# Cross attention on eight cores: VectorE's division work is written once ahead of its branch, TensorE's branch moves ahead of its last products, and ScalarE takes two bias additions and an early table

## The chip, the cores and the metric

The kernel runs on all 8 cores of one Trainium2 chip, one batch element on each core; the cores exchange nothing. The metric is the device time of the slowest core in microseconds, as the median of several runs. PE is TensorE, DVE is VectorE, ACT is ScalarE, POOL is GpSimd and SP is SyncE. Each engine has a sequencer, which takes the instructions in order and hands the work to the engine.

## The reference

Per batch element: 512 queries and 512 keys of width 256, 16 heads of 16 channels, all in float32.

```python
Q = query @ Wq.T + bq ; K = key_value @ Wk.T + bk ; V = key_value @ Wv.T + bv   # 16 heads of 16
attn = softmax(Q K^T / sqrt(16))
context = attn @ V
x = context @ W_o.T + b_o + query
return (x - mean(x)) / sqrt(var(x) + 1e-5) * ln_gamma + ln_beta
```

## The kernel before

Everything stays on the chip between one load and one store. The order on each engine is written out by hand, with semaphores between the engines; there is no scheduler.

**Steps.** The heads are taken in 4 groups of 4, the keys in 4 tiles of 128: 16 steps `n`, four for each group. `score(u)` on TensorE makes the scores of one step (two PSUM halves of 1,024 columns, three such slots in turn), ScalarE takes `Exp` of each half into `probs`, and `attend(n)` multiplies `probs` with V and a column block of ones, so that the PSUM bank `pv` of the group collects both the weighted sum and the sum of the weights. The exponent takes no maximum: a bound on the scores is worked out first (`find_peaks`, `find_bound`, `compare_bound`) and written to `bounded`. If it fails, each engine goes into a general path that does everything again with the row maxima; if it holds, as it does for these inputs, the general path is jumped over. So each engine reads `bounded` once (`value_load`) and has an `If(flag == 0)` with the general path in it. The program holds the code of `If` first and that of `Else` behind it.

**The last group.** Its `attend` is cut in two halves of 256 queries: `attend(n, 0)` for steps 12 to 15 and then `attend(n, 1)` for the same steps. The second half may only write its bank when VectorE has read group 2 out of it (`pv_copied`).

**VectorE** divides each group by its sums as it is finished: `turn` (a transpose out of PSUM), `invert`, `divide`, called `normalize_group`; groups 0 and 1 together are turned back (`turn_back`) and split in two rounded parts (`split_context`), which the output products need. `split_x` makes the two parts of the residual, `begin_output` writes a column to the output banks, and `normalize_last` does the last group in halves. `divide_groups` holds all of that in order and stands twice, in the `If` and in the `Else`, behind VectorE's read of the flag and its branch (L729 to L731).

**The end.** For each of four row tiles TensorE adds eight products (`output_first`, `output_last`), ScalarE takes the mean square (`Square` with accumulation), GpSimd the inverse root, and VectorE does `gain` and `scale` and so frees the tile for the store. TensorE's flag and branch come behind its last output product (L389 to L391).

**The start.** The first half of Q0 gets its bias from ScalarE, its second half (`second_half_queries`) and all three parts of K0 (`first_block_keys`) from VectorE.

Of the kernel before, what the change touches and what calls it, by code (L numbers as in the profile page):

```python
# [7 lines left out]
B, S, D, HEADS = 8, 512, 256, 16  # L8
# [3 lines left out]
T = S // P  # L12
# [53 lines left out]
def cross_attention(nc, packed, vectors_in, out):  # L66
    with ExitStack() as stack:
# [161 lines left out]
        def _(pe):  # L229
# [145 lines left out]
                    find_bound()  # L375
            for n in range(7, STEPS - T):
                attend(n)
            for half in range(2):
                for n in range(STEPS - T, STEPS):
                    attend(n, half)  # L380
            pe.wait_ge(x_split, 1)
            pe.wait_ge(centre_ready, 1)
            pe.wait_ge(context_low, 1)
            pe.wait_ge(o_w_split, 1)
            for t in range(T):
                output_first(0, t)
                output_last(0, t)

            pe.wait_ge(bound_known, 1)  # L389
            flag = pe.value_load(bounded[0:1, 0:1])  # L390
            with pe.If(flag == 0):  # L391
                i = 0
                for g in range(GROUPS):
                    for j in range(GROUP):
                        if i == 0:
                            pe.wait_ge(result_ready, T)
# [12 lines left out]
                        pe.wait_ge(row_copied, i + 1)  # L409
                        if j == 0:  # L410
                            pe.wait_ge(pv_copied, DIVIDED + (g if g == GROUPS - 1 else max(g - 1, 0)))
                        for q0, q1 in ((0, HALF), (HALF, S)):
                            for kt in range(T):
                                last = nc.tensor.matmul(
                                    context_bank(g, q0, q1)[LANES * j:LANES * (j + 1)], v_ones[:, kt, GROUP * g + j, :],
                                    row_probsT[:, kt, q0:q1], start=kt == 0, stop=kt == T - 1)
                        last.then_inc(row_used, 1)
                        i += 1
                pe.wait_ge(context_low, 2)
                for t in range(T):  # L420
                    output_first(1, t)
                    output_last(1, t)

        @block.scalar
        def _(act):
            def mean_squares(run):
                for t in range(T):
                    act.wait_ge(y_ready, run * T + t + 1)
                    nc.scalar.activation(squares[:, t], y_eps[t], ACT.Square, scale=D ** -0.5,  # L429
                                         accum_out=var[:, t:t + 1]).then_inc(var_ready, 1)  # L430

            def store(run):
                t0, t1 = STORES[1]
                act.wait_ge(result_ready, run * T + t1)
                act.dma_start(out_rows[:, t0:t1], result[:, t0:t1]).then_inc(stored, 16)


            act.wait_ge(power_ready, 1)
            nc.scalar.activation(spare[:], minus_half[:], ACT.Exp)

            act.wait_ge(qk_bias_loaded, 16)
            act.wait_ge(q_projected[Q0_FIRST], 1)
            nc.scalar.activation(q_rows[:, 0, 0:HALF], q0_banks[0], ACT.Identity,  # L443
                                 bias=qk_bias[:, Q0:Q0 + 1]).then_inc(q_biased[Q0_FIRST], 1)
            for u, (n, half) in enumerate(UNITS):
                if n >= PROBS:
                    act.wait_ge(probs_used, n - PROBS + 1)
                for part in range(2):
                    s = 2 * u + part
                    if n < STEPS - 1:  # L450
                        q0, q1 = (0, S) if half is None else (half * HALF, (half + 1) * HALF)
                        act.wait_ge(scores_ready, s + 1)
                        of = scores[:, (s + 1) % SLOTS, :, 0:q1 - q0]
                        to = probs[:, n % PROBS, 2 * part:2 * part + 2, q0:q1]
                    else:

# [3 lines left out]
                    nc.scalar.activation(to, of, ACT.Exp, scale=SCORE_SCALE).then_inc(probs_ready, 1)  # L460

            act.wait_ge(bound_known, 1)
            flag = act.value_load(bounded[0:1, 0:1])
            with act.If(flag == 0):
                mean_squares(0)
                store(0)
                for i in range(HEADS):
                    act.wait_ge(minus_max_ready, i + 1)
# [3 lines left out]
                mean_squares(1)  # L472
                store(1)
            with act.Else():
                mean_squares(0)
                store(0)

        @block.vector
        def _(dve):
# [3 lines left out]
            def first_block_keys(i):  # L483
# [5 lines left out]
            def second_half_queries():  # L489
                dve.wait_ge(q_projected[Q0_SECOND], 1)  # L490
                add_bias(q_rows[:, 0, HALF:S], q0_banks[1], Q0).then_inc(q_biased[Q0_SECOND], 1)

            def second_block_queries():
                dve.wait_ge(q_projected[Q1_WHOLE], 1)
# [150 lines left out]
            def finish(run):  # L645
                normalize_last(run, 0)
                normalize_last(run, 1)
                layer_norm(run)
# [34 lines left out]
            def layer_norm(run):  # L683
                for t in range(T):
                    gain(run, t)
                    scale(run, t)

            def divide_groups():
                normalize_group(0, 0)
                split_x()  # L690
                begin_output(0, (0, 1))
                begin_output(0, (2, 3))
                normalize_group(0, 1)
                turn_back(0, 0)
                split_context(0)
                normalize_group(0, 2)
                finish(0)

            nc.vector.memset(warm[:], 0.0).then_inc(warm_ready, 1)  # L699
            first_block_keys(K0_FIRST)  # L700
            second_half_queries()
            first_block_keys(K0_SECOND)
            double_queries(1)
            first_block_keys(K0_REST)
            part_queries(1)
            spread_keys(1)
            second_block_queries()
# [17 lines left out]
            centre_matrix()  # L725
            compare_bound()


            dve.wait_ge(bound_known, 1)  # L729
            flag = dve.value_load(bounded[0:1, 0:1])  # L730
            with dve.If(flag == 0):  # L731
                divide_groups()
                i = 0
                for g in range(GROUPS):
                    for _ in range(GROUP):
                        dve.wait_ge(row_scores, i + 1)
                        nc.vector.reduce_max(row_max[:], row_banks, AX.X).then_inc(row_max_ready, 1)
                        dve.wait_ge(row_max_ready, i + 1)
                        nc.vector.tensor_scalar(minus_max[:], row_max[:], -SCORE_SCALE, None, ALU.mult).then_inc(
                            minus_max_ready, 1)  # L740
                        dve.wait_ge(row_turned, i + 1)
                        if i:
                            dve.wait_ge(row_used, i)
                        nc.vector.tensor_copy(row_probsT[:], row_banks).then_inc(row_copied, 1)
                        i += 1
                    if g < GROUPS - 1:
                        normalize_group(1, g)
# [1 line left out]
                        turn_back(1, 0)  # L749
                        split_context(1)  # L750
                begin_output(1, (0, 1, 2, 3))
                finish(1)
            with dve.Else():
                divide_groups()

        @block.gpsimd
        def _(pool):
# [75 lines left out]
```

## Time and profile before

| | us |
|---|---|
| median of 3 runs (65.81 to 66.03) | 65.83 |
| the profiled execution, its own time | 66.46 |
| its span on the slowest core, core 5 | 64.8 |
| spans of the eight cores | 63.1 to 64.8 |
| TensorE busy in the span | 51.8 |
| ScalarE busy | 36.3 |
| VectorE busy | 36.2 |
| GpSimd busy | 3.4 |

The profiled execution took 1.7 us more than its span, and was itself 0.63 us above the median. All trace times are of core 5, counted from the start of its span, where nothing else is said. A float32 product stands in the trace as two products, a rounded one (fp32r) as one. An engine's name with a q behind it is its sequencer.

### The profile page before, as it was taken

The page shows a single profiled execution, that of the slowest core. Times are in us where ns is not written, and L with a number is a line of the kernel's source. Part 1 is how long each engine was busy: PE and PEld are TensorE (multiplying, and loading weights), DVE is VectorE, ACT ScalarE, POOL GpSimd, SP SyncE. Part 2 cuts the span into 40 slices and gives each one's busy share as a digit, 9 for nine tenths or more (in the row PEclk, how much of TensorE's full clock was granted, in tenths as well). Part 3 has the DMA queues.
Part 4 walks back from the last instruction along what each step waited for, and adds up shares of the span by engine and source line. Part 5 has one row for each costly group of instructions (what it writes and reads, how often), then busy time and mean ns, then how long its engine had stood idle before and what let it go on. Part 6 is the DMA issues. An engine that isn't in the chain of part 4 may idle for free.

```text
span 64.8 us, 1252 instructions; the slowest of 8 cores (63.1 to 64.8 us)
## 1 busy us (share of the span) xinstructions
PE 51.8 (80%) x404; PEld 26.1 (40%) x404; DVE 36.2 (56%) x90; ACT 36.3 (56%) x46; POOL 3.4 (5%) x10
## 2 busy tenths in 40 slices
PE   0899989998998889888898888989999399991000
PEld 0327635644445546545123332133333269980000
DVE  2000023679487289877899710069988878278400
ACT  2600205439779999999999999998000001942000
POOL 4200000000000000000000000000000000084000
PEclk9999999999999999999999999999999999999955
DMA  0699998940000000000000000000000000000720
GB/s 0 161 302 183 186 145 142 278 185 0 0 0 0 10 0 5 0 0 0 0 0 5 0 0 5 10 5 5 0 0 0 0 10 0 0 10 18 235 77 9
DMA packets 2011, 3.22 MB, mean 50 GB/s; under 512 B 208, under 2 KB 976, under 8 KB 2000
## 3 DMA queue, kind: packets, MB, share of 16 engines
q1 hardware_dynamic: 1856, 2.96, 19.0%
q10 hardware_dynamic: 144, 0.13, 0.6%
q8 instruction: 5, 0.08, 0.6%
q14 instruction: 6, 0.05, 0.3%
HBM read 2.56 MB, written 0.52 MB: 48 GB/s over the span
## 4 chain that ended last, share of the span: by engine, by line
PE 39%; ACT 20%; DVE 16%; issue 15%; DVEq 2%; POOL 1%; POOLq 0%; ACTq 0%
PE scores L293 19%; ACT probs L460 18%; PE pv L232 8%; PE pv L349 6%; PE pv L311 5%; DVE turned L599 3%; DVE gained L671 2%; ACT L429 2%; DVE x_low L582 2%; DVE x_high L576 2%; DVE context L610 1%; DVE contextT L617 1%; PE scores L332 1%; DVE result L680 1%; POOL rstd L761 1%
## 5 line engine op out<-in xcount | busy, mean ns | idle before, releaser
L460 ACT ACTIVATE probs<-scores 128x1024 f32<-128x1024 f32 (+1 forms) x34 | 31.3, 973 | 6.1 <-PE scores L293 5.4
L311 PE MATMUL pv<-probs,v_ones 128*32 128x512 f32 (+1 forms) x160 | 15.4, 512 | 1.3 <-DVE turned L599 1.3
L232 PE MATMUL pv<-inputs 128*128 128x256 f32 (+1 forms) x40 | 10.0, 380 | 0.0
L232 PEld LDWEIGHTS pv<-inputs 128*128 128x128 f32 x40 | 6.8, 203 | 4.7 <-issue 4.2
L293 PE MATMUL scores<-q_high,k_parts 32*128 32x512 f32 x48 | 6.1, 489 | 2.6 <-ACT probs L460 2.6
L311 PEld LDWEIGHTS pv<-probs,v_ones 128*32 128x32 f32 x160 | 4.6, 109 | 8.8 <-issue 7.9
L481 DVE TENSOR_SCALAR k_rows<-pv,inputs 128x128 f32<-128x128 f32 (+2 forms) x4 | 1.9, 484 | 9.0 <-PE pv L232 9.0
L429 ACT ACT_TABLE_LOAD x1 | 1.3, 1283 | 9.7 <-PE scores L340 9.7
L293 PEld LDWEIGHTS scores<-q_high,k_parts 32*128 32x128 f32 x48 | 2.6, 181 | 9.1 <-issue 9.1
L293 PE MATMUL scores<-q_rows,k_rows 16*128 16x512 f32 (+1 forms) x40 | 4.8, 551 | 0.9 <-ACT probs L460 0.4
L293 PE MATMUL scores<-q_low,k_parts 16*128 16x512 f32 x48 | 5.2, 393 | 0.0
L599 DVE STREAM_TRANSPOSE turned<-pv 128x512 f32<-128x512 f32 (+1 forms) x5 | 3.0, 599 | 3.8 <-PE pv L311 3.7
L349 PE MATMUL pv<-warm 128*128 128x512 bf16 x8 | 3.6, 628 | 1.9 <-DVE warm L699 1.9
L761 POOL TENSOR_TENSOR rstd<-var,minus_half 128x1 f32<-128x1 f32 x4 | 2.2, 548 | 55.6 <-ACT squares L429 55.6
L272 PE MATMUL pv<-inputs 128*128 128x256 f32 x16 | 4.5, 405 | 0.0
L272 PEld LDWEIGHTS pv<-inputs 128*128 128x128 f32 x16 | 2.7, 189 | 1.7 <-issue 1.5
L443 ACT ACTIVATE q_rows<-pv,inputs 128x256 f32<-128x256 f32 x1 | 0.5, 474 | 4.5 <-PE pv L232 4.5
L481 DVE TENSOR_SCALAR q_rows<-pv,inputs 128x256 f32<-128x256 f32 (+1 forms) x2 | 1.2, 616 | 3.0 <-PE pv L232 3.0
L332 PE MATMUL scores<-centre,x_high 128*128 128x256 f32 x8 | 2.7, 364 | 0.0
L293 PEld LDWEIGHTS scores<-q_rows,k_rows 16*128 16x128 f32 x40 | 1.7, 183 | 2.6 <-issue 2.6
L293 PEld LDWEIGHTS scores<-q_low,k_parts 16*128 16x128 f32 x48 | 2.7, 185 | 0.0
L349 PEld LDWEIGHTS pv<-warm 128*128 128x128 bf16 x8 | 1.0, 139 | 3.5 <-issue 3.5
(57 smaller groups left out, 53.4 us busy)
## 6 DMA issues: line engine op xcount, KB each, us to landing
inputs<-packed SPq DMA_DIRECT2D x5, 256.0 KB, 8.4
inputs<-packed SPq DMA_DIRECT2D x1, 388.0 KB, 3.8
inputs<-packed SPq DMA_DIRECT2D x1, 324.0 KB, 7.8
vectors<-vectors_in SPq DMA_DIRECT2D x1, 256.0 KB, 7.7
out<-result SPq DMA_DIRECT2D x1, 256.0 KB, 2.8
inputs<-packed SPq DMA_DIRECT2D x1, 128.0 KB, 7.9
vectors<-vectors_in SPq DMA_DIRECT2D x1, 128.0 KB, 8.7
out<-result ACTq DMA_DIRECT2D x1, 128.0 KB, 2.5
```

What stands on the lines that cost most here:

```text
L232: last = nc.tensor.matmul(bank, w[:, c], source[:, c], start=c == 0, stop=c == C - 1)
L272: last = nc.tensor.matmul(bank, key_tile(t)[:, c], v_w[:, c], start=c == 0, stop=c == C - 1)
L293: last = nc.tensor.matmul(score_bank(u, j)[:, 0:q1 - q0], keys[:, kt * P:(kt + 1) * P], queries[:, q0:q1], start=i == 0, stop=i == terms - 1)
L311: last = nc.tensor.matmul(context_bank(g, q0, q1)[LANES * j:LANES * (j + 1)], v_ones[:, kt, GROUP * g + j, :], probs[:, n % PROBS, j, q0:q ...
L332: nc.tensor.matmul(y_bank[t], part[:, t // 2, c, in_half], centre[:, c], start=c == 0 and part is x_high, stop=False)
L349: nc.tensor.matmul(pv[:, 0, :], warm[:, 0:P], warm[:], start=True, stop=True)
L429: nc.scalar.activation(squares[:, t], y_eps[t], ACT.Square, scale=D ** -0.5, accum_out=var[:, t:t + 1]).then_inc(var_ready, 1)
L460: nc.scalar.activation(to, of, ACT.Exp, scale=SCORE_SCALE).then_inc(probs_ready, 1)
L481: return nc.vector.tensor_scalar(rows, bank, qk_bias[:, n:n + 1], None, ALU.add)
L576: last = nc.vector.tensor_scalar(x_high[:, half, c], xT[half][:, c], qk_bias[:, O_BIAS + c:O_BIAS + c + 1], None, ALU.add)
L599: nc.vector.transpose(turned[:, b0:b1].rearrange("p n r -> p (n r)"), context_bank(g, b0 * LANES, b1 * LANES)).then_inc(pv_copied, 1)
L761: nc.gpsimd.tensor_tensor(rstd[:, t:t + 1], var[:, t:t + 1], minus_half[:], ALU.pow).then_inc(rstd_ready, 1)
```

## The change

On VectorE the code of `divide_groups` and `layer_norm` is no longer in the two arms: it stands once, ahead of the branch. The flag is read between the two halves of `normalize_last`, and the branch is VectorE's last instruction of the ordinary path. The memsets of tiles 2 and 3 move behind the division of group 1. On TensorE the flag and the branch move from the end to the place between the two halves of the last group; what is left (`last_products`) stands in both arms. ScalarE adds the bias to Q0's second half and K0's last 256 columns, each right behind two exponentials, and runs a `Square` on one column first thing in either arm, so that the table of `Square` is asked for there. In the general path, which these inputs do not take, ScalarE also does the negated maximum and the copy of the turned probabilities.

```diff
             for n in range(7, STEPS - T):
                 attend(n)
-            for half in range(2):
+            for n in range(STEPS - T, STEPS):
+                attend(n, 0)
+
+            def last_products():
                 for n in range(STEPS - T, STEPS):
-                    attend(n, half)
-            pe.wait_ge(x_split, 1)
...
-            for t in range(T):
-                output_first(0, t)
-                output_last(0, t)
+                    attend(n, 1)
+                pe.wait_ge(x_split, 1)
...
+                for t in range(T):
+                    output_first(0, t)
+                    output_last(0, t)
+
 
             pe.wait_ge(bound_known, 1)
             flag = pe.value_load(bounded[0:1, 0:1])
             with pe.If(flag == 0):
+                last_products()
                 i = 0
...
+            with pe.Else():
+                last_products()
```

```diff
+            def biased(rows, bank, n):
+                return nc.scalar.activation(rows, bank, ACT.Identity, bias=qk_bias[:, n:n + 1])
...
                     nc.scalar.activation(to, of, ACT.Exp, scale=SCORE_SCALE).then_inc(probs_ready, 1)
+                if u == 0:
+                    act.wait_ge(q_projected[Q0_SECOND], 1)
+                    biased(q_rows[:, 0, HALF:S], q0_banks[1], Q0).then_inc(q_biased[Q0_SECOND], 1)
+                elif u == 1:
+                    act.wait_ge(k_projected[K0_REST], 1)
+                    biased(k_rows[:, 0, K0_SPANS[K0_REST]], k0_banks[K0_REST], K0).then_inc(k_biased[K0_REST], 1)
...
+            def bring_table():
+
+                nc.scalar.activation(spare[:], minus_half[:], ACT.Square)
...
             with act.Else():
-                mean_squares(0)
-                store(0)
+                bring_table()
+                finish(0)
```

```diff
             nc.vector.memset(warm[:], 0.0).then_inc(warm_ready, 1)
             first_block_keys(K0_FIRST)
-            second_half_queries()
             first_block_keys(K0_SECOND)
             double_queries(1)
-            first_block_keys(K0_REST)
             part_queries(1)
...
             compare_bound()
 
-
+            normalize_group(0, 0)
+            split_x()
+            begin_output(0, (0, 1))
+            normalize_group(0, 1)
+            begin_output(0, (2, 3))
+            turn_back(0, 0)
+            split_context(0)
+            normalize_group(0, 2)
+            normalize_last(0, 0)
             dve.wait_ge(bound_known, 1)
             flag = dve.value_load(bounded[0:1, 0:1])
+            normalize_last(0, 1)
+            layer_norm()
             with dve.If(flag == 0):
-                divide_groups()
                 i = 0
...
-                finish(1)
-            with dve.Else():
-                divide_groups()
+                normalize_last(1, 0)
+                normalize_last(1, 1)
+                layer_norm_again()
```

TensorE, at the last step of the first half of the last group; before, the second half and the outputs follow without a branch:

```order
L311 MATMUL pv<-probs,v_ones 32x256 [waits probs_ready]
L311 MATMUL pv<-probs,v_ones 32x256 x3
L311 MATMUL pv<-probs,v_ones 32x256 [waits probs_ready,pv_copied]
L311 MATMUL pv<-probs,v_ones 32x256 x3
L311 MATMUL pv<-probs,v_ones 32x256 [waits probs_ready]
```

TensorE at the same place of the changed program (`last_products` of the `If` arm follows directly, the same rows in the `Else` arm stand behind the whole general path):

```order
L311 MATMUL pv<-probs,v_ones 32x256 [waits probs_ready]
L311 MATMUL pv<-probs,v_ones 32x256 x3
L394 TENSOR_LOAD bounded [waits bound_known]
L395 COMPARE_AND_BRANCH
L311 MATMUL pv<-probs,v_ones 32x256 [waits probs_ready,pv_copied]
L311 MATMUL pv<-probs,v_ones 32x256 x3
```

The flag and the branch now stand in front of 4 steps of products and all output products, which were ahead of them.

VectorE behind the bound, before:

```order
L563 TENSOR_SCALAR bounded<-score_bound 1x1 [waits bound_found]
L730 TENSOR_LOAD bounded [waits bound_known]
L731 COMPARE_AND_BRANCH
L599 STREAM_TRANSPOSE turned<-pv 128x512 [waits probs_used]
L605 RECIPROCAL recip<-turned 128x16 [waits pv_copied]
```

VectorE at the same place of the changed program:

```order
L587 TENSOR_SCALAR bounded<-score_bound 1x1 [waits bound_found]
L623 STREAM_TRANSPOSE turned<-pv 128x512 [waits probs_used]
L629 RECIPROCAL recip<-turned 128x16 [waits pv_copied]
L634 TENSOR_TENSOR context<-turned,recip 128x16x16 [waits recip_ready]
L600 TENSOR_SCALAR x_high<-inputs 128x256 x4
```

The branch is gone from between the bound and the first transpose; it now stands behind the last `scale`.

## Rows read from the trace of the kernel before

**Rows 1.** Chain that ended last: start us, duration us, what

```profile
39.35 0.07 DVEq L731
39.42 2.93 issue
...
54.83 1.23 ACT L429
...
60.46 0.48 DVE result L680
```

**Rows 2.** Timeline of PE (start us, us, line, operation, [idle before <-releaser])

```profile
43.01 7.08 PE L311 MATMUL pv<-probs,v_ones 128*32 128x512 f32 x80
51.37 1.93 PE L311 MATMUL pv<-probs,v_ones 128*32 128x256 f32 x32 [1.28 <-DVE turned L599]
...
57.94 0.59 PE L340 MATMUL scores<-o_w_centred,contextT 128*128 128x256 f32 x2
```

**Rows 3.** Timeline of DVE: the transposes of groups 0, 1 and 2

```profile
42.43 0.72 DVE L599 STREAM_TRANSPOSE turned<-pv 128x512 f32<-128x512 f32 x1 [3.74 <-PE pv L311]
...
46.86 0.71 DVE L599 STREAM_TRANSPOSE turned<-pv 128x512 f32<-128x512 f32 x1
...
50.51 0.71 DVE L599 STREAM_TRANSPOSE turned<-pv 128x512 f32<-128x512 f32 x1
```

**Rows 4.** PE's sequencer by line: ns min/median/max, first to last start; last row core 7

```profile
L302 PEldq EVENT_SEMAPHORE  x1: 51/51/51, 48.6 to 48.6; - x1
L389 PEldq EVENT_SEMAPHORE  x1: 51/51/51, 55.9 to 55.9; - x1
L391 PEldq COMPARE_BRANCH  x1: 3742/3742/3742, 56.5 to 56.5; - x1
L391 PEldq COMPARE_BRANCH  x1: 3382/3382/3382, 56.1 to 56.1; - x1
```

**Rows 5.** Page, DMA queues: kind, packets, MB, share

```profile
q8 instruction: 5, 0.08, 0.6%
```

**Rows 6.** Windows: us, busy (x) of PE, PEld, DVE, ACT, POOL; clock, DMA share, GB/s

```profile
40.30:41.00 0.70, 0.67 (x9) 0.33 (x9) 0.00 (x0) 0.70 (x1) 0.00 (x0) 1.00 0.05 12
42.90:43.50 0.60, 0.60 (x12) 0.20 (x12) 0.50 (x2) 0.49 (x2) 0.00 (x0) 1.00 0.05 14
51.40:53.30 1.90, 1.90 (x33) 1.13 (x33) 1.48 (x5) 0.00 (x0) 0.00 (x0) 1.00 0.03 9
57.50:58.85 1.35, 1.03 (x8) 0.63 (x6) 1.18 (x3) 0.57 (x3) 0.86 (x2) 1.00 0.06 12
41.20:52.50 11.30, 9.75 (x120) 3.70 (x116) 8.93 (x25) 3.84 (x4) 0.00 (x0) 1.00 0.01 3
```

**Rows 7.** Windows of core 1 behind its last product, columns as in group 6

```profile
57.30:58.50 1.20, 0.00 (x0) 0.00 (x0) 1.03 (x3) 0.48 (x2) 0.49 (x2) 1.00 0.03 7
59.50:60.50 1.00, 0.00 (x0) 0.00 (x0) 0.21 (x1) 0.00 (x0) 0.00 (x0) 0.55 0.48 150
```

**Rows 8.** Chain: PE's first products, and 256-column projections at the start and later

```profile
1.88 3.57 PE pv L349 x8
5.45 1.71 PE pv L232 x4
...
9.52 1.71 PE pv L232 x8
```

**Rows 9.** Timeline of POOL at the last row tile

```profile
59.25 0.55 POOL L761 TENSOR_TENSOR rstd<-var,minus_half 128x1 f32<-128x1 f32 x1 [0.71 <-ACT squares L429]
```

**Rows 10.** Timeline of ACT and DVE at the start

```profile
7.26 0.47 ACT L443 ACTIVATE q_rows<-pv,inputs 128x256 f32<-128x256 f32 x1 [4.51 <-PE pv L232]
9.60 1.09 ACT L460 ACTIVATE probs<-scores 128x512 f32<-128x512 f32 x2 [1.87 <-PE scores L293]
10.69 0.48 DVE L481 TENSOR_SCALAR q_rows<-pv,inputs 128x256 f32<-128x256 f32 x1 [2.14 <-PE pv L232]
14.36 1.94 ACT L460 ACTIVATE probs<-scores 128x1024 f32<-128x1024 f32 x2 [1.06 <-PE scores L293]
```

More of the change, by code:

```diff
@@ L377, in _ @@
                 attend(n)
-            for half in range(2):
+            for n in range(STEPS - T, STEPS):
+                attend(n, 0)
+            def last_products():
                 for n in range(STEPS - T, STEPS):
-                    attend(n, half)
-            pe.wait_ge(x_split, 1)
-            pe.wait_ge(centre_ready, 1)
-            pe.wait_ge(context_low, 1)
-            pe.wait_ge(o_w_split, 1)
-            for t in range(T):
-                output_first(0, t)
-                output_last(0, t)
+                    attend(n, 1)
+                pe.wait_ge(x_split, 1)
+                pe.wait_ge(centre_ready, 1)
+                pe.wait_ge(context_low, 1)
+                pe.wait_ge(o_w_split, 1)
+                for t in range(T):
+                    output_first(0, t)
+                    output_last(0, t)
             pe.wait_ge(bound_known, 1)
@@ L441, in _ @@
             act.wait_ge(qk_bias_loaded, 16)
+            def biased(rows, bank, n):
+                return nc.scalar.activation(rows, bank, ACT.Identity, bias=qk_bias[:, n:n + 1])
             act.wait_ge(q_projected[Q0_FIRST], 1)
-            nc.scalar.activation(q_rows[:, 0, 0:HALF], q0_banks[0], ACT.Identity,
-                                 bias=qk_bias[:, Q0:Q0 + 1]).then_inc(q_biased[Q0_FIRST], 1)
+            biased(q_rows[:, 0, 0:HALF], q0_banks[0], Q0).then_inc(q_biased[Q0_FIRST], 1)
             for u, (n, half) in enumerate(UNITS):
@@ L460, in _, with finish @@
                     nc.scalar.activation(to, of, ACT.Exp, scale=SCORE_SCALE).then_inc(probs_ready, 1)
+                if u == 0:
[4 more added lines that the diff above has]
+                    biased(k_rows[:, 0, K0_SPANS[K0_REST]], k0_banks[K0_REST], K0).then_inc(k_biased[K0_REST], 1)
+            def finish(run):
+                mean_squares(run)
+                store(run)
+            def bring_table():
+                nc.scalar.activation(spare[:], minus_half[:], ACT.Square)
             act.wait_ge(bound_known, 1)
@@ L464, in _ @@
             with act.If(flag == 0):
-                mean_squares(0)
-                store(0)
+                bring_table()
+                finish(0)
                 for i in range(HEADS):
+                    act.wait_ge(row_max_ready, i + 1)
+                    nc.scalar.activation(minus_max[:], row_max[:], ACT.Identity, scale=-SCORE_SCALE).then_inc(minus_max_ready, 1)
                     act.wait_ge(minus_max_ready, i + 1)
@@ L471, in _ @@
                                              bias=minus_max[:, t:t + 1]).then_inc(row_probs_ready, 1)
-                mean_squares(1)
-                store(1)
+                    act.wait_ge(row_turned, i + 1)
+                    if i:
+                        act.wait_ge(row_used, i)
+                    nc.scalar.activation(row_probsT[:], row_banks, ACT.Identity).then_inc(row_copied, 1)
+                finish(1)
             with act.Else():
-                mean_squares(0)
-                store(0)
+                bring_table()
+                finish(0)
         @block.vector
@@ L487, in first_block_keys @@
                 add_bias(k_rows[:, 0, K0_SPANS[i]], k0_banks[i], K0).then_inc(k_biased[i], 1)
-            def second_half_queries():
-                dve.wait_ge(q_projected[Q0_SECOND], 1)
-                add_bias(q_rows[:, 0, HALF:S], q0_banks[1], Q0).then_inc(q_biased[Q0_SECOND], 1)
             def second_block_queries():
@@ L643, in begin_output @@
                     nc.vector.memset(y_eps[t][:, D:D + 1], (LN_EPS * D) ** 0.5).then_inc(y_begun, 1)
[L645 to L648, printed above, removed]
             def centre_weights():
@@ L681, in scale, with layer_norm, layer_norm_again @@
                                                ALU.add).then_inc(result_ready, 1)
-            def layer_norm(run):
+            def layer_norm():
                 for t in range(T):
[L685 to L697, printed above, removed]
+                    gain(0, t)
+                    scale(0, t)
+            def layer_norm_again():
+                dve.wait_ge(var_ready, 2 * T)
+                for t in range(T):
+                    nc.vector.tensor_tensor(gained[:, t], y_bank[t], gamma, ALU.mult).then_inc(gained_ready, 1)
+                dve.wait_ge(gained_ready, 2 * T)
+                dve.wait_ge(rstd_ready, 2 * T)
+                dve.wait_ge(stored, 16 * len(STORES))
+                for t in range(T):
+                    nc.vector.scalar_tensor_tensor(result[:, t], gained[:, t], rstd[:, t:t + 1], beta, ALU.mult,
+                                                   ALU.add).then_inc(result_ready, 1)
             nc.vector.memset(warm[:], 0.0).then_inc(warm_ready, 1)
             first_block_keys(K0_FIRST)
-            second_half_queries()
             first_block_keys(K0_SECOND)
             double_queries(1)
-            first_block_keys(K0_REST)
             part_queries(1)
@@ L737, in _ @@
                         nc.vector.reduce_max(row_max[:], row_banks, AX.X).then_inc(row_max_ready, 1)
[L738 to L744, printed above, removed]
                         i += 1
```

## The prediction, made before the changed kernel ran

> **What bounds the kernel now.** I read the chain first. Up to 45 us it alternates between ScalarE's exponentials and the scores, and nothing in the change shortens that. Behind it the chain goes through VectorE. VectorE branches at 39.35 us and then does nothing for 2.93 us [rows 1]; its first transpose has stood idle for 3.74 us, though the products that it names were long done [rows 3]. So VectorE is late with every group after it. That reaches TensorE once: the first half of the last group ends at 43.01 + 7.08 = 50.09 us and the second starts at 51.37, 1.28 us idle, released by the transpose of group 2 [rows 2]. From 51.37 to the last product's end, 57.94 + 0.59 = 58.53, TensorE runs without a gap (7.16 us), then the last row tile passes through ScalarE, GpSimd and VectorE to 60.46 + 0.48 = 60.94 [rows 1, 2]. The table load of `Square` (1.23 us) sits in the chain at 54.83, and makes VectorE's four `gain` and `scale` pairs late [rows 1].
>
> TensorE's sequencer runs ahead of its array. It is at the first wait of the second half at 48.6 us, 1.5 us before the array has finished the first half, and at the flag's wait at 55.9. The branch starts at 56.5 and holds the sequencer for 3.742 us on this core, 3.382 on core 7 [rows 4]. At the end of the program nobody waits for that.
>
> **VectorE's branch goes last: gain up to 1.28 us.** The first transpose now starts at 42.43 - 3.74 = 38.7. Its group and `split_x` took 46.86 - 42.43 = 4.43 us [rows 3], so they end at 43.1. Group 1 waits for `attend(7)`: 80 recorded products in 7.08 us are 64 of 512 columns' worth, eight of which (one step) take 0.88 us, so two steps end at 44.8 [rows 2]. From group 1's transpose to group 2's took 50.51 - 46.86 = 3.65 us [rows 3]: group 2 is read from 48.45 and free at 49.2, before the array has ended the first half at 50.09. The 1.28 us wait is gone. The new branch at the end lies beside the store, which takes from 60.94 to the span's end at 64.8; the hold of 3 to 3.7 us, if there is one, fits. The flag's read between the halves falls into VectorE's new slack. Cost 0.
>
> **ScalarE's two bias additions: 0.** ScalarE takes 0.47 us for 256 columns, VectorE 0.48. VectorE began Q0's second half at 10.69, just when ScalarE's two exponentials ended (9.60 + 1.09) [rows 10]; K0's rest comes in the 1.06 us gap that ScalarE has before 14.36 [rows 10]. Without that cover it would be at most 2 x 0.47.
>
> **The early table: gain 0.56 us.** The load moves to ScalarE's idle time behind the exponentials. The last tile then goes by its own pace: inverse root 59.25 to 59.80, `scale` 0.1 later at 59.90 in place of 60.46 [rows 1, 9]. TensorE's 58.53 is not moved by it, so the rest of the 1.23 us buys nothing.
>
> **TensorE's branch moves to the middle: loss.** The sequencer comes to the branch at 48.6 plus the flag's 0.6 (55.9 to 56.5), 49.25 [rows 4]. A hold of 3.74 ends at 53.0, two waits and the first load later (0.27) the second half starts at 53.25, where it was 51.37: +1.9 us; with 3.38, +1.5.
>
> What is the hold? Traffic of 12 GB/s comes 1 us behind either branch (VectorE's in 40.3 to 41.0, TensorE's in 57.5 to 58.85), while the data queues rest [rows 6]. I read it as the fetch of the code that is jumped to. The target in the changed program lies beyond the general path again, even further away.
> The Trainium skill says so in "Runtime: NRT & Kernel Launch", Instruction fetch mechanics: a taken branch to a page that isn't held waits for a DMA of that page. The trace agrees with 3.742 us.
> Against it stands "Advanced Engine Details and Errata", Control Flow Timing, also in the Trainium skill, with about 108 ns for a compare-and-branch; by it the sum would be 64.0, the fourth rival below.
>
> **A second fetch: loss.** VectorE's code came in twice: at 40.3, and at 42.9 right after it resumed [rows 6]. A read on TensorE's queue is 0.08 MB / 5 = 16 KB [rows 5]; between the read at 41.2 and the next, early in 51.4 to 53.3, it ran 120 products, 116 loads and some 20 waits, 256 instructions [rows 6]. So code comes in blocks of 256, and the next block is asked for only after resuming. Counting the changed program (a float32 product is four instructions, a rounded one two, a wait one), the branch is number 749, the target 2810, and blocks end at about 800 + 256k: the target is 35 to 51 instructions ahead of its block's end, while `last_products` has about 150. That is two steps of products, perhaps a part of the third. The rest waits for the next block: asked 0.7 us after resuming (42.35 to 42.9, rounded up), about 1 us of transfer, and as long behind the transfer as at the first branch (39.35 + 0.07 + 2.93 - 41.0 = 1.35): 53.0 + 3.1 = 56.1. Then 1.5 steps (0.7 us) and the outputs (58.53 - 53.30 = 5.2) remain: TensorE ends at 62.1, without this wait at 53.25 + 7.16 = 60.4. Bounds: 0, if the next block is there in time, and 2.3, if only two steps run first. I take 1.7, as the sum gives.
>
> **The clock: loss.** Core 1's last product is over before 57.3, and its granted clock is halfway down within 59.5 to 60.5: 1.00, then 0.50, 1.2 GHz [rows 7]. Idle stretches of 3.2 and some 1.7 us in the middle are of that size; today's is 1.28, at 1.00. At the start four products of 256 columns took 1.71 us, as long as eight later: half the pace, for at least 5.3 us from the first product at 1.9 to 7.2 [rows 8]. If the low level covers as much behind the gap, it costs half of it, 2.65 us; the other end is 0. I take 1.5, a little over the middle, since the slowest of eight cores counts.
> The Trainium skill, "TensorE: Matmul & The Clock Gate", HAM oscillation, has the same mechanism: waits between bursts of products lower the clock, and the next burst runs slow. No row of this kernel has such a gap in the middle.
>
> **The sum.** +1.9 (hold) +1.7 (second fetch) +1.5 (clock) -0.56 (table) = +4.5 us. The 1.28 us of VectorE's branch is inside the first term, since the hold replaces that wait. The profiled execution would go from 66.46 to 71.0 and its span from 64.8 to 69.3; on the median, 65.83 + 4.5 = 70.3.
>
> **The rivals.**
> 1. The hold and the clock, but no second wait: +1.9 + 1.5 - 0.56 = +2.8, 68.7. For it: no row shows a wait for a following block, and the block count is mine. Against: VectorE's second read came after it had resumed.
> 2. The hold and the second wait, but the clock stays: +3.0, 68.9. For it: the 1.28 us gap left it at 1.00. Against: the new gaps are longer than core 1's 2.3 us.
> 3. The hold alone: +1.3, 67.2.
> 4. Faster: the hold is short here. The second half would start at 50.1, and the change brings 1.28 + 0.56 = 1.8 us: 64.0. It decides by the hold: 49.25 + hold + 0.27 breaks even at 51.37 + 0.56, which is 2.4 us. For it: TensorE's 3.742 us stands at the program's end, and a part of it might be the wait for its products up to 58.53. Against: core 7 and core 5 differ by 0.36 us with the same products behind the branch, VectorE had 3.0 us with nothing in flight, and in both cases traffic begins 1 us after the branch.
> 5. The changes don't act: the branch hold just fills the old gap and the table gains nothing; within 0.5%. Only with a hold of about 2.4 us.
>
> **How the numbers follow.** A difference of 0.5% (0.33 us) is about what a measurement of this kernel can tell from none. Forecast 0.45, rival 1 0.20, rival 2 0.10, rival 3 0.12, rival 4 0.08, rival 5 0.02, slower than all of it 0.03. Range: from rival 3's lower side, 67.0, to the forecast with both unknown terms near their ends (2.0 + 2.2 in place of 3.2), 71.5; this leaves out rival 4, rival 5 and both tails. Faster 0.08, same 0.02, slower 0.90.
>
> **What would show it.** In the changed profile: VectorE's first transpose near 38.7 and group 2's near 48.5; TensorE's branch near 49.2, lasting 3.4 to 3.7 us; an idle array from 50.1 to 53.2; a second gap two or three steps later, of 1 to 2 us, with instruction traffic in it; 256-column products at twice their duration, with a granted clock of 0.5; and the table load near 46 to 48, out of the chain. A branch of TensorE of less than 2.4 us would make the sign wrong; an unbroken run of products from 53.2 would take out the second fetch.

## The result: 2.8% slower, with the hold as forecast and no second wait for code

| | before | changed |
|---|---|---|
| median, us | 65.93 (4 runs, 65.81 to 66.22) | 67.52 (4 runs, 67.34 to 68.08) |
| ratio | | 1.028, 95% interval 1.022 to 1.034 |
| profiled execution, us | 66.46 | 67.43 |
| span of the slowest core, core 5 in both | 64.8 | 65.8 |

The forecast was 70.3, in a range of 67.0 to 71.5: the sign was right, the size was not. The movement of 1.6 us (1.8 by the ratio, which leaves out executions in which some cores of one die ran at a lower clock) is about a third of the 4.5 that the sum gave. The changed kernel's timeline of PE on core 5 shows the place (columns as in [rows 2]), and then that of DVE and ACT:

```profile
42.52 7.08 PE L311 MATMUL pv<-probs,v_ones 128*32 128x512 f32 x80
...
52.76 2.50 PE L311 MATMUL pv<-probs,v_ones 128*32 128x256 f32 x32 [3.15 <-issue]
...
60.90 0.59 PE L340 MATMUL scores<-o_w_centred,contextT 128*128 128x256 f32 x2
```

```profile
38.14 0.72 DVE L623 STREAM_TRANSPOSE turned<-pv 128x512 f32<-128x512 f32 x1
...
44.65 0.72 DVE L623 STREAM_TRANSPOSE turned<-pv 128x512 f32<-128x512 f32 x1 [1.80 <-PE pv L311]
44.68 1.28 ACT L483 ACT_TABLE_LOAD   x1
...
48.32 0.71 DVE L623 STREAM_TRANSPOSE turned<-pv 128x512 f32<-128x512 f32 x1
...
62.87 0.48 DVE L699 SCALAR_TENSOR_TENSOR result<-gained,rstd,vectors 128x256 f32<-128x256 f32 x1 [0.27 <-POOL rstd L780]
```

This core is 0.5 us ahead in the middle (the 80 products start at 42.52, in [rows 2] at 43.01). It was so from the start: its first exponential begins at 9.13, for 9.60 in [rows 10]. Over the eight cores that moment spreads from 8.4 to 10.0 us here and from 8.5 to 9.9 before, so the change did not bring it. VectorE's part did what was forecast: its transposes start 4.3 us and 2.2 us earlier than in [rows 3] (38.14 and 48.32 for 42.43 and 50.51), and none is late for TensorE. The array now waits 3.15 us for its own sequencer ("issue"). The sequencer's rows, against [rows 4]:

```profile
L393 PEldq EVENT_SEMAPHORE  x1: 51/51/51, 48.1 to 48.1; - x1
L395 PEldq COMPARE_BRANCH  x1: 3690/3690/3690, 48.8 to 48.8; - x1
```

The windows of core 5 (columns as in [rows 6]) show the read of code 1.0 us behind the start of the branch, nothing behind it until the sequencer resumes, and then the clock:

```profile
49.84:51.10 1.26, 0.00 (x0) 0.00 (x0) 0.95 (x4) 0.00 (x0) 0.00 (x0) 1.00 0.06 13
51.10:52.50 1.40, 0.00 (x0) 0.00 (x0) 0.52 (x2) 0.00 (x0) 0.00 (x0) 1.00 0.00 0
...
53.80:54.80 1.00, 1.00 (x19) 0.43 (x8) 0.00 (x0) 0.00 (x0) 0.00 (x0) 0.59 0.06 16
...
53.98:57.39 3.41, 3.41 (x26) 2.40 (x16) 1.39 (x4) 0.00 (x0) 0.00 (x0) 0.50 0.00 0
57.40:61.50 4.10, 4.10 (x29) 3.56 (x27) 2.25 (x5) 1.43 (x6) 1.64 (x3) 1.00 0.00 0
```

The next block of code is read at 53.8 to 54.8, as forecast after the sequencer has resumed, but the array works right through it: there is no second gap. The clock of core 5 is at 1.2 GHz from 53.98 to 57.39 and full behind that. From the second half's start to the last product's end it takes 61.49 - 52.76 = 8.73 us, 1.57 more than the 7.16 of before. But in this execution only three of eight cores fell:

```profile
core 0: 65.2 us, clock 1.000
...
core 3: 64.8 us, clock 0.982
core 4: 65.4 us, clock 0.961
core 5: 65.8 us, clock 0.962
core 6: 64.9 us, clock 0.956
```

Cores 4, 5 and 6 fell in the middle, core 3 only after its last product. Core 0 takes 7.2 us for the same products, as before. The length of the idle stretch alone does not decide it: core 6 fell after 2.82 us and core 7 did not after 3.30. Over six executions of the changed kernel three to seven cores have a mean granted clock under 0.98, which in the profiled one marks the cores that fell in the middle; none has fewer than this one.

The last difference is behind the last result. In the kernel before it is finished at 60.94 and the span ends at 64.8, 3.9 us later; here it is finished at 62.87 + 0.48 = 63.35 and the span ends at 65.8, 2.4 us later. The page's row of TensorE's code reads and the dma view's row of the last store (from issue to landing, us), before and changed:

```profile
out<-result SPq DMA_DIRECT2D x1, 128.0 KB, 3.5
```

```profile
q8 instruction: 4, 0.07, 0.4%
...
out<-result SPq DMA_DIRECT2D x1, 128.0 KB, 2.1
```

So on core 5 the change is +1.87 (gap 3.15 for 1.28), +1.57 (clock), -0.56 (1.85 us from the last product to the last result, in place of 2.41), -1.4 (store) and -0.5 (early start) = +1.0 us of span, 64.8 to 65.8.

### The profile page after: what moved, and what is told of

Same layout as the page of the kernel before. It is cut to its first block, busy times and chain, and to the rows that moved or that the text cites. A ratio compares the mean times of both kernels' runs of the same rounds, so it can differ in the third digit from the quotient of the medians.

```text
span 65.8 us, 1253 instructions; the slowest of 8 cores (64.2 to 65.8 us)
## 1 busy us (share of the span) xinstructions
PE 52.7 (80%) x404; PEld 27.0 (41%) x404; DVE 35.8 (54%) x88; ACT 37.6 (57%) x49; POOL 3.4 (5%) x10
## 4 chain that ended last, share of the span: by engine, by line
PE 49%; ACT 24%; issue 12%; DVE 9%; POOLq 1%; DVEq 0%; ACTq 0%
ACT probs L469 23%; PE scores L293 22%; PE pv L311 7%; PE pv L349 5%; PE pv L232 4%; PE scores L332 4%; PE scores L340 3%; DVE turned L623 3%; PE scores L335 3%; DVE contextT L641 1%; POOLq L67 1%; DVE recip L629 1%; DVE context L634 1%; DVE warm L718 1%; ACT squares L436 1%
## 5 line engine op out<-in xcount | busy, mean ns | idle before, releaser
L311 PE MATMUL pv<-probs,v_ones 128*32 128x512 f32 (+1 forms) x160 | 16.0, 528 | 3.2 <-issue 3.2
L436 ACT ACTIVATE squares<-scores 128x257 f32<-128x257 f32 x4 | 1.6, 388 | 14.0 <-PE scores L340 14.0
L232 PE MATMUL pv<-inputs 128*128 128x256 f32 (+1 forms) x40 | 9.4, 367 | 0.0
L509 DVE TENSOR_SCALAR k_rows<-pv,inputs 128x128 f32<-128x128 f32 (+1 forms) x3 | 1.5, 484 | 9.9 <-PE pv L232 9.9
L450 ACT ACTIVATE q_rows<-pv,inputs 128x256 f32<-128x256 f32 x2 | 1.0, 476 | 4.1 <-PE pv L232 4.1
L340 PE MATMUL scores<-o_w_centred,contextT 128*128 128x256 f32 x8 | 2.6, 418 | 0.0
L690 DVE TENSOR_TENSOR gained<-scores,vectors 128x256 f32<-128x256 f32 x4 | 1.7, 424 | 1.6 <-ACT squares L436 1.3
```

The source lines that it names most:

```text
L232: last = nc.tensor.matmul(bank, w[:, c], source[:, c], start=c == 0, stop=c == C - 1)
L311: last = nc.tensor.matmul(context_bank(g, q0, q1)[LANES * j:LANES * (j + 1)], v_ones[:, kt, GROUP * g + j, :], probs[:, n % PROBS, j, q0:q ...
L340: nc.tensor.matmul(y_bank[t], contextT[:, 1, t * P:(t + 1) * P], o_w_centred[:], start=False, stop=True).then_inc(y_ready, 1)
```

## Experiments

All ratios are to the kernel before, timed on the same chip; their intervals are of 95%. "The way to the end" is the time from the end of the last result to the end of the span.

### 1. TensorE's branch back to the end (pe_end)

```diff
+            last_products()
             pe.wait_ge(bound_known, 1)
             flag = pe.value_load(bounded[0:1, 0:1])
             with pe.If(flag == 0):
-                last_products()
...
-            with pe.Else():
-                last_products()
```

> The changed kernel with TensorE's flag and branch back behind its last output product; VectorE's and ScalarE's parts stay as changed. Theory A (the loss is TensorE's branch in the middle, and what follows from it): no idle stretch between the two halves of the last group, the branch lasts 3.3 to 3.8 us behind the last product where nobody waits, no core's clock falls before the end, and the time is that of before less 1.28 (the wait), 0.56 (the table) and about 0.7 (a shorter way from the last result to the end of the store): about 63.4, between 63.1 and 63.9. Theory B (the loss comes from VectorE's or ScalarE's part): at least 66.

Ratio 0.974 (0.970 to 0.978), 64.4 us. Theory B falls: the other parts of the change are worth 2.6%, and TensorE's part in their company costs 5.4% of the time before. The array runs from the first half into the second without a gap (the 112 products are the 80 of the first half's stretch and the 32 of the second), no clock falls early:

```profile
42.51 8.81 PE L311 MATMUL pv<-probs,v_ones 128*32 128x512 f32 x112
```
 
The time is 0.5 above the upper bound named, because the way to the end is 3.4 to 4.0 us here, not the shorter one that I had put in.

### 2. The arms exchanged (arms)

```diff
-            with pe.If(flag == 0):
-                last_products()
+            with pe.If(flag != 0):
+                last_products()
+            with pe.Else():
                 i = 0
...
-            with pe.Else():
-                last_products()
```

> The changed kernel with the two arms of TensorE's branch exchanged (the ordinary arm comes first in the program, so that the branch is not taken and the sequencer runs on in the code behind it; the jump over the general path comes at the end of that arm). Place of the branch and all work as in the changed kernel. Theory A1 (the hold is the fetch of the code that is jumped to): the branch lasts under 0.3 us, the second half starts at the end of the first, and the time is about 63.4 (63.1 to 63.9). Theory A2 (the hold belongs to a branch of TensorE as such, or to the products in flight): the branch still lasts 3.3 to 3.8 us and the time stays at 67.5.

Ratio 0.965 (0.961 to 0.969), 64.0 us: the fastest version of all. The sequencer's row of the branch line on core 0 has two instructions, the branch in the middle and, at 54.6, the jump at the end of the arm:

```profile
L395 PEldq COMPARE_BRANCH  x2: 83/1736/3389, 49.4 to 54.6; - x2
```

The branch at the same place, with the same products in flight, takes 83 ns when it is not taken, and the jump over the general path takes 3,389. So the hold is not that of the compare-and-branch at this place, nor of the products in flight. That it is the code at the target, and not the jump as such, experiments 5 and 6 show: there taken jumps of at most 152 instructions take 0.22 and 0.36 us. The array has no gap between the halves. Theory A1 stands; the time is 0.1 us above its upper bound.

### 3. TensorE's part alone (pe_only)

The diff is TensorE's part of the change, put on the kernel before.

> The kernel before with TensorE's part of the change alone (flag and branch between the two halves, the rest in both arms). Theory A: the branch starts near 49.2 and lasts 3.3 to 3.8 us, the second half starts near 53.2, 1.8 us later than before, on some cores the clock falls and costs up to 1.6 more; table and store as before: 67.6 to 69.3, taken 68.5. Theory B (the branch is harmless, the loss comes from the other parts): 65.9.

Ratio 1.024 (1.021 to 1.026), 67.8 us, between the bounds named. The second half starts at 51.9 to 53.7, six of eight cores fall to 1.2 GHz for a part of their last products, and the way to the end is 2.1 to 2.4 us, not as before, as I had expected of the store. The branch in the middle costs 1.6 us here, less than the 5.4% of experiment 1, since VectorE would have held the second half for 1.1 to 1.4 us anyhow, and since the mean way to the end falls by 1.3 us here and by 1.0 there (3.5 to 2.2, and 3.7 to 2.8).

### 4. The early table alone (table_only)

```diff
             with act.Else():
+                nc.scalar.activation(spare[:], minus_half[:], ACT.Square)
                 mean_squares(0)
```

> The kernel before with the early Square on ScalarE alone. Theory S (the stores profit too, since the first two start earlier against the last): 0.56 us from the end of the last result and about 0.7 us from the way to the store's end: 64.7 (64.4 to 65.0). Theory T (the table's 0.56 us alone): 65.4.

Ratio 0.986 (0.982 to 0.991). From the last product to the last result 1.87 us on every core. Theory S falls: the first two stores are issued earlier against the last (57.5, 59.1 and 60.1 on core 0), and the way to the end is still 3.4 to 4.0 us. The shorter store of the changed kernel has another cause. The timing does not fix the size: the 0.56 us would give 0.991, and the ratio rests on four of twelve executions (65.0 to 65.8 us), while six others took 66.0 to 66.4. The trace shows 1.87 us in place of 2.41, with the 1.1 to 1.4 us between the halves and the way to the end as before.

### 5. The jump at the end made short (short_end)

In the kernel before, the body of TensorE's `If` is one wait instead of the 570 instructions as written of the general path.

```diff
             with pe.If(flag == 0):
-                i = 0
-                for g in range(GROUPS):
...
+                pe.wait_ge(context_low, 1)
```

> The kernel before with TensorE's part of the general path left out (these inputs don't take it), so that the jump at TensorE's end is a short one into code that is already held. Everything that runs in the ordinary path is the same. Theory F (16 KB reads of TensorE's code, caused by the long jump, run beside the stores and make them land later): the branch lasts under 0.3 us, no read on the queue q8 behind 55 us, the way from the last result to the span's end is 2.1 to 2.7 us in place of 3.2 to 3.9, the time falls by 0.8 to 1.3 us: ratio 0.980 to 0.988. Theory N (nobody waits for that code): ratio 1.00, the same way to the end.

Ratio 0.981 (0.976 to 0.985), 64.8 us, and nothing that runs was changed. The branch's row, and the page's and the dma view's rows of code reads and last store:

```profile
L391 PEldq COMPARE_BRANCH  x1: 223/223/223, 56.9 to 56.9; - x1
```

```profile
q8 instruction: 3, 0.05, 0.3%
...
out<-result SPq DMA_DIRECT2D x1, 128.0 KB, 1.7
```

The two reads of 16 KB behind 55 us are gone (before, on core 5, the second began at 60.99 us and the last store was issued at 61.03). The last store lands 1.7 us after its issue in place of 3.5, the span ends 0.3 us behind its landing in both, and the way to the end is 2.1 to 2.2 us on all cores. From the last product to the last result it is 2.41 us as before. So my sentence that nobody waits for TensorE's branch at the program's end was wrong: its code reads run beside the stores, and with them gone the store lands earlier. Over the kernels:

| kernel | 16 KB reads of code behind 55 us, per core | way to the end, us |
|---|---|---|
| before | 2 | 3.2 to 3.9 |
| pe_end, table_only, dve_only | 2 | 3.4 to 4.0 |
| bias_only | 2 | 2.9 to 3.5 |
| arms | 2, the first at 54.6 to 55.6 | 2.9 to 3.2 |
| short_mid | 1, over before the first store is issued | 2.5 to 2.9 |
| shift128, shift192 | 1, over before the first store is issued | 2.4 to 3.2 |
| changed, fill, no_table | 0 | 2.4 to 3.3 |
| pe_only | 0 | 2.1 to 2.4 |
| short_end | 0 | 2.1 to 2.2 |

Within the changed kernel cores 0, 1 and 7 have the long way (3.1 to 3.2), and there the 8 KB read behind VectorE's last branch, at 62.8 to 62.9, took 1.3 to 1.5 us; where it took 0.4 to 0.9 the way is 2.4 to 2.6. Which of the two delays the other is not shown. But the versions whose VectorE branches last and that have no 16 KB read behind 55 us (changed, fill, no_table) all have this 8 KB read beside the last store and a way of 2.4 to 3.3 us; in pe_only and short_end, whose VectorE branches ahead of its division, the last 8 KB read is over before the last store is issued, and the way is 2.1 to 2.4. Between pe_only and no_table, whose ordinary paths differ by VectorE's part and the bias additions alone, the mean way grows by 0.5 us.

### 6. The jump in the middle made short (short_mid)

The same cut, on the changed kernel; `last_products` still stands in both arms.

> The changed kernel with TensorE's part of the general path left out (these inputs don't take it; last_products still stands in both arms), so that the jump in the middle is 152 instructions long, into code that is already held. Theory A1 (the hold is a code fetch): branch under 0.3 us, the second half follows the first at once, no clock falls, and with no 16 KB read beside the stores the way from the last result to the end is 2.1 to 3.0 us: 0.6 us below the version with exchanged arms, ratio to before 0.950 to 0.960. Theory A2 (a taken branch of TensorE costs 3.4 us however far it goes): as the changed kernel, ratio 1.02 to 1.03.

Ratio 0.990 (0.984 to 0.995), not 0.950 to 0.960. The hold is gone, but something else is there. PE's timeline of core 5, and the windows around the gap:

```profile
47.53 3.66 PE L311 MATMUL pv<-probs,v_ones 128*32 128x512 f32 x60
52.62 0.64 PE L311 MATMUL pv<-probs,v_ones 128*32 128x256 f32 x8 [1.43 <-issue]
```

```profile
49.60:50.15 0.55, 0.55 (x18) 0.37 (x13) 0.45 (x2) 0.00 (x0) 0.00 (x0) 1.00 0.00 0
50.15:51.15 1.00, 1.00 (x20) 0.55 (x13) 0.69 (x4) 0.00 (x0) 0.00 (x0) 1.00 0.06 16
51.19:52.60 1.41, 0.00 (x0) 0.00 (x0) 0.69 (x2) 0.00 (x0) 0.00 (x0) 1.00 0.00 0
```

The branch takes 0.36 us, the sequencer goes through the waits of all four steps of the second half by 50.0, and then it has no code: the array stands still from 51.19 to 52.62. The next block is read from 50.15 to 51.15, and the sequencer goes on 1.5 us after the end of that read. The gap is 1.15 to 1.70 us on the eight cores, and no clock falls in it. This is the second wait that I had forecast, in another kernel and at another place. The block ends 53 to 69 instructions behind the target, between the last step's wait and the first wait of the outputs. With the target at number 902 by my count that is 955 to 971; I had put block ends near 800 and 1,056. I had read the end of a block off the moment at which the next one is asked for, and that comes earlier.

### 7. The same code, moved by 128 and 192 instructions (shift128, shift192)

```diff
                 for t in range(T):
                     output_first(1, t)
                     output_last(1, t)
+                for _ in range(128):      # 192 in shift192
+                    pe.wait_ge(bound_known, 1)
             with pe.Else():
                 last_products()
```

> The changed kernel with 128 semaphore waits at the end of TensorE's general arm, which is not run: the target of the jump moves 128 instructions back, everything that runs is the same. Theory B1 (code comes in blocks of 256 instructions, the next one is asked for after resuming; the block's end lies where the version with the short jump stood still, 53 to 69 instructions behind instruction 902): from the target 65 to 81 instructions are held, the second half of the last group and no more; then the array stands idle for about 1 us before the output products, with a 16 KB read ahead of that; more cores see a lower clock; ratio to before 1.040 to 1.065. Theory B2 (no second read matters): no second gap, 1.028.

> As the version with 128 waits, with 192: 1 to 17 instructions are held from the target. Theory B1: the second half starts 2.5 to 3 us later than in the changed kernel, since the next block is asked for as soon as the sequencer resumes, and takes as long as the first; ratio to before 1.060 to 1.100. Theory B2: 1.028.

Ratios 1.043 (1.036 to 1.050) and 1.089 (1.084 to 1.095), 69.2 and 72.2 us, for waits that never run. PE's timeline of core 5, shift128 and then shift192:

```profile
53.19 1.93 PE L311 MATMUL pv<-probs,v_ones 128*32 128x256 f32 x30 [2.88 <-issue]
56.11 0.59 PE L311 MATMUL pv<-probs,v_ones 128*32 128x256 f32 x2 [0.99 <-issue]
```

```profile
56.38 1.93 PE L311 MATMUL pv<-probs,v_ones 128*32 128x256 f32 x16 [6.11 <-issue]
```

With 128 the second gap is there, 0.99 us behind the second half, as said, but on cores 1, 2 and 5 only. On the other five the clock fell, their second half takes longer and covers the read: core 4 has 0.44 us left, cores 0, 3, 6 and 7 none. With 192 the two waits merge into one of 6.11 us, and all eight cores run at 1.2 GHz for 4.2 to 5.8 of the 9.2 to 9.9 us of their last products. Reads of code stand in two of these three windows of shift192, with nothing between them:

```profile
50.40:51.80 1.40, 0.00 (x0) 0.00 (x0) 1.09 (x4) 0.00 (x0) 0.00 (x0) 1.00 0.06 12
51.80:53.70 1.90, 0.00 (x0) 0.00 (x0) 0.49 (x2) 0.00 (x0) 0.00 (x0) 1.00 0.00 0
53.80:55.00 1.20, 0.00 (x0) 0.00 (x0) 0.00 (x0) 0.00 (x0) 0.00 (x0) 1.00 0.05 14
```

Theory B1 holds in both. In the changed kernel itself the target (2810) is by the same count 193 to 209 instructions ahead of its block's end, more than the 150 that are left to run. That it had no second wait is luck of the layout.
The Trainium skill, "Runtime: NRT & Kernel Launch", Instruction fetch mechanics, has blocks of 256 instructions of which two are held. The blocks of 256 agree with the shifted gap and with the jump of 152 instructions in 0.36 us; that two are held no run here shows.

### 8. The idle stretch filled (fill)

```diff
+            pe.wait_ge(probs_ready, 2 * len(UNITS))
+            for _ in range(3):
+                nc.tensor.matmul(scores[:, 1, 0, :], ident, k_rows[:, 0], start=True, stop=True)
             pe.wait_ge(bound_known, 1)
             flag = pe.value_load(bounded[0:1, 0:1])
```

> The changed kernel with three more float32 products of 512 columns (2.6 us of array time, into score banks that nobody reads any more) between the first half of the last group and TensorE's branch. The idle stretch of 3 us is filled, the hold stays. Theory C (the clock's fall is the idle stretch's doing): no core's clock falls before the last product, the outputs run at full pace on every core, the second half starts up to 0.4 us later than in the changed kernel since the branch comes later: ratio to before 1.010 to 1.022. Theory D (the clock has nothing to do with it): some cores fall all the same, ratio 1.03.

Ratio 1.016 (1.011 to 1.021), 67.1 us. The filler ends at 52 to 53 and leaves gaps of at most 0.6 us; no core's clock falls before its last product, and every core takes 7.2 us from there. So the fall is the idle stretch's doing, and it is worth at least 1.2% (1.028 to 1.016), 0.8 us. The filler also puts the branch 0.2 us later behind the last exponential, and the second half's start 0.3 us later, so the clock's part is 0.8 to 1.1 us.

### 9. Without the early table (no_table)

The changed kernel without `bring_table()`.

> The changed kernel without ScalarE's early Square. The table is loaded behind the first output product again. From the last product to the last result 2.41 us in place of 1.85, nothing else moves: 0.56 us slower than the changed kernel, ratio to before 1.032 to 1.040. Rival: the store gives it back, no difference to the changed kernel (1.028).

Ratio 1.035 (1.027 to 1.042). From the last product to the last result 2.33 us on every core in place of 1.85: 0.48, not 0.56 (the other 0.08 is VectorE's part, which has 2.33 alone in experiment 10), and the way to the end is 2.4 to 3.3 us. The interval touches the changed kernel's 1.028, so that the timing alone would not tell; the trace does.

### 10. VectorE's part alone, and the bias additions alone (dve_only, bias_only)

```diff
+            divide_groups()
             dve.wait_ge(bound_known, 1)
             flag = dve.value_load(bounded[0:1, 0:1])
             with dve.If(flag == 0):
-                divide_groups()
...
-            with dve.Else():
-                divide_groups()
```

> The kernel before with VectorE's part alone: the division work once and ahead of its branch, the branch last. Theory A: the wait of 1.28 us between the halves is gone, from the last product to the last result 2.41 us as before, the long read of TensorE's code still beside the stores: 1.1 to 1.3 us faster, ratio 0.979 to 0.986. Rival: the time is given back by VectorE's branch at the end, ratio 1.00.

> The kernel before with the two bias additions of the start on ScalarE in place of VectorE, alone. Theory A: both lie in ScalarE's gaps, ratio 0.997 to 1.003. Rival: ScalarE's exponentials are pushed back by up to 0.5 us, ratio 1.008.

VectorE's part: 0.987 (0.982 to 0.992), just above the 0.979 to 0.986 that were expected; no gap between the halves. From the last product to the last result it takes 2.33 us, not 2.41 as before. The bias additions: 0.997 (0.993 to 1.001), as expected. Table and VectorE's part together give 0.973, and experiment 1 measured 0.974, but with the table's ratio as loose as it is this is no close test.

## Why the prediction was off

- **VectorE's branch goes last.** Right for the wait: first transpose at 38.1, group 2's at 48.3 (forecast 38.7 and 48.5, in an execution that is half a microsecond early), the 1.28 us wait gone; alone it is worth 1.3%. But its "Cost 0" for the branch at the end did not hold: between two versions without a 16 KB read at the end, the one with VectorE's part has a way to the end that is 0.5 us longer (experiment 5).
- **ScalarE's bias additions: 0.** Right (experiment 10).
- **The early table: 0.56.** Right alone, 1.87 us in place of 2.41; in the changed kernel 0.48 of the 0.56 are the table's (experiment 9).
- **TensorE's hold.** Right: forecast 3.4 to 3.7 us from 49.2, with a gap of 3.16 us; measured 3.36 to 3.84 and 3.15 on core 5. Mean over the cores 1.2 us before and 3.0 now. Its cause was shown by exchanging the arms and by the short jumps. Rival 4, a short hold here, falls.
- **A second fetch: 1.7.** This is the step that failed: the term was 1.7 us and it measured 0. The mechanism exists (experiments 6 and 7), with the waits that the working gives. The error was the phase of the blocks: I took the request for the next block as the mark of a block's end, and counted 35 to 51 instructions from the target where there are 193 to 209. Bounds of 0 and 2.3 were named; the value should not have been near the upper one on a phase that no row showed. That the changed kernel had no such wait was luck of the layout, not something that the prediction could have read.
- **The clock: 1.5.** The size was right where it happened, 1.57 us on core 5. In the profiled execution it fell on three of eight cores, and core 5 was the slowest by 0.4 only. By experiment 8 it is worth 0.8 to 1.1 us of the metric, a half to three quarters of what I put in.
- **Left out of the sum: the store.** This term was put at nothing. Taking TensorE's long jump away from the end takes two 16 KB reads of code from beside the stores. Experiment 5 has this alone: 1.9%, 1.3 us. In the changed kernel the mean way to the end over the cores fell from 3.5 to 2.8 us. I had called the cost of the branch at the end nothing and named as its cover that nobody waits for TensorE; the store lands later beside its reads.

Of the cases, rival 3 (the hold alone, 67.2) gave the number, and not by its own account: the hold (+1.8), 0.8 to 1.1 of clock, the table with VectorE's 0.08 (-0.56) and the store (-0.7) make +1.3 to +1.6, for a measured 1.6 to 1.8.

What stays open: why a code read beside a store makes it later by as much as 1.8 us was not taken apart; that both share DMA engines is what the timings suggest, and no run shows which engine carried which. Nor is it shown what decides when the next block is asked for.

## What to carry to other kernels

A taken branch over a long unused path is not a small instruction: price it as a read of code (3.3 to 4.0 us on TensorE here), place it where the engine is idle, or let the arm that runs come first so that it is not taken (0.965 in place of 1.028 here; a jump over the other arm then stands at its end). Look also for what the read does to others, above all to the last stores, and remember that the length of code that never runs can decide the time: 192 unused waits cost 6%. A gap that is opened in front of the last products costs more than its length if the clock falls in it.

## What the runs showed of the hardware

- TensorE's compare-and-branch: 83 ns not taken (arms), 223 and 361 ns taken with the target at most 152 instructions on (short_end, short_mid), 3.3 to 4.0 us over the general path of some 1,900 instructions, with a read of 16 KB that begins 0.9 to 1.6 us behind its start.
The Trainium skill's 108 ns ("Advanced Engine Details and Errata", Control Flow Timing) is near the first of these only.
- Behind the end of a read of code the sequencer needs another 1.4 to 1.5 us before it runs it, at the jump and at a block's end alike.
- With two 16 KB reads of code behind TensorE's last branch the last store of 128 KB lands in 3.5 us, without them in 1.7 (before, short_end).
- TensorE's clock fell to 1.2 GHz after idle stretches of 2.8 to 3.4 us on some cores and not on others, and after idle stretches of about 6 us on all eight. After idle stretches of 1.1 to 1.7 us (before, short_mid) it stayed. The same last products took 7.2 us where it stayed at 2.4 GHz and 8.7 us on core 5 of the changed kernel.
